# Laying out V in two halves, and issuing the weight loads of layers 2 to 5 from ScalarE

## The edit

The ten transfers of a tile's V are issued as two sets of five, each after its own half has been evacuated, and each with a semaphore of its own; ScalarE waits before it overwrites a half only for that half of the tile before. TensorE waits for both. The weights of layers 2 to 5 (eight transfers a layer) are issued from ScalarE, three at the end of one step and five at the end of the next. The last residual's two semaphores are made once for both calls.

```diff
-        v_moved = sem("v_moved")
-        V_MOVES, FFN_LOADS = 10 * 16, 4 * 16
+        v_moved = [sem(f"v_moved_{half}") for half in range(2)]
+        V_MOVES, FFN_LOADS = 5 * 16, 4 * 16
...
-            def move_v(i):
+            def move_v(i, half):
                 if not plan.whole(i):
                     return
                 s = i % 2
-                sp.wait_ge(v_evac, plan.of_key_half(i, 1))
+                sp.wait_ge(v_evac, plan.of_key_half(i, half))
                 if i >= 2:
                     wait(sp, o_done, len(PARTS) * plan.wholes[i - 1])
-                for h in range(2):
-                    now, before, into = v_tok[:, s, h, :], ...
+                now, before, into = v_tok[:, s, half, :], ...
...
             load_rest_of_first_layers(sp)
             for i in range(plan.count):
-                move_v(i)
-                into, l = i - plan.starts[plan.layer[i]], plan.layer[i] + 1
-                if 2 <= l < DEPTH and into == 0:
-                    load_scales(sp, l)
-                    load_kv(sp, l)
-                    load_q(sp, l)
-                if 2 <= l < DEPTH and into == 2:
-                    load_wo(sp, l)
-                    load_ffn(sp, l)
+                move_v(i, 0)
+                move_v(i, 1)
...
                 if part == 0:
-                    pe.wait_ge(v_moved, V_MOVES * plan.wholes[i + 1])
+                    for moved in v_moved:
+                        pe.wait_ge(moved, V_MOVES * plan.wholes[i + 1])
...
             def evac_v(i, half):
                 act.wait_ge(v_full, plan.of_key_half(i, half))
-                wait(act, v_moved, V_MOVES * plan.wholes[i])
+                wait(act, v_moved[half], V_MOVES * plan.wholes[i])
...
                 square_k(i + 1, 0)
                 evac_o(i - 1, 0)
+                if 1 <= i <= plan.count and i - 1 in plan.starts and plan.layer[i - 1] + 1 in range(2, DEPTH):
+                    load_scales(act, plan.layer[i - 1] + 1)
+                    load_kv(act, plan.layer[i - 1] + 1)
+                    load_q(act, plan.layer[i - 1] + 1)
+                if 2 <= i <= plan.count + 1 and i - 2 in plan.starts and plan.layer[i - 2] + 1 in range(2, DEPTH):
+                    load_wo(act, plan.layer[i - 2] + 1)
+                    load_ffn(act, plan.layer[i - 2] + 1)
```

More of the change, by code:

```diff
@@ L252, in layernorm_to_columns, with add_half_of_columns @@
             block.gpsimd(gpsimd)
-def add_half_of_columns(nc, base, xT, ident, psum, name, first):
+def add_half_of_columns(nc, base, xT, ident, psum, half_turned, half_added, before, first):
     with ExitStack() as ctx:
-        sem = lambda n: ctx.enter_context(nc.semaphore(f"{name}_{n}"))
-        turned, added = sem("turned"), sem("added")
         block = ctx.enter_context(nc.Block())
@@ L267, in _ @@
                 nc.tensor.transpose(psum[:, k, 0:P], xT[:, c:c + P], ident[:])
-                nc.tensor.transpose(psum[:, k, P:2 * P], xT[:, c + 1:c + 1 + P], ident[:]).then_inc(turned, 1)
+                nc.tensor.transpose(psum[:, k, P:2 * P], xT[:, c + 1:c + 1 + P], ident[:]).then_inc(half_turned, 1)
         @block.vector
@@ L272, in _ @@
             for k, t in enumerate(tiles):
-                dve.wait_ge(turned, k + 1)
+                dve.wait_ge(half_turned, before + k + 1)
                 row = base[:, t, :].rearrange("p (s d) -> p s d", s=2)
                 halves = psum[:, k, 0:3 * P].rearrange("p (s d) -> p s d", s=2)[:, :, 0:64]
-                dve.scalar_tensor_tensor(row, halves, 0.5, row, ALU.mult, ALU.add).then_inc(added, 1)
+                dve.scalar_tensor_tensor(row, halves, 0.5, row, ALU.mult, ALU.add).then_inc(half_added, 1)
 class Plan:
@@ L451, in by_head, with load_kv @@
             return ap.rearrange("p (h d) -> p h d", d=DHEAD)
-        def load_kv(sp, l):
+        def load_kv(eng, l):
             if l >= 2:
[L455 to L459, removed]
+                eng.wait_ge(k_full, plan.of_key_half(plan.starts[l - 1] - 1, 1))
+                eng.wait_ge(v_full, plan.of_key_half(plan.starts[l - 1] - 1, 1))
+            eng.dma_start(w_qkv[:, l % 2, INNER:], dram["Wqkv"][l][:, INNER:]).then_inc(kv_loaded[l % 2], 16)
@@ L460, in load_q, with load_scales @@
+        def load_q(eng, l):
             if l >= 2:
-                sp.wait_ge(q_full, plan.of_half(plan.starts[l - 1] - 1, 1))
-            sp.dma_start(w_qkv[:, l % 2, :INNER], dram["Wqkv"][l][:, :INNER]).then_inc(q_loaded[l % 2], 16)
-        def load_scales(sp, l):
+                eng.wait_ge(q_full, plan.of_half(plan.starts[l - 1] - 1, 1))
+            eng.dma_start(w_qkv[:, l % 2, :INNER], dram["Wqkv"][l][:, :INNER]).then_inc(q_loaded[l % 2], 16)
+        def load_scales(eng, l):
             if l >= 2:
-                sp.wait_ge(tables_done, plan.starts[l - 1])
-            sp.dma_start(qk_scales[:, l % 2, :], dram["qk_scales"][l]).then_inc(scales_loaded[l % 2], 16)
@@ L469, in load_wo @@
-        def load_wo(sp, l):
+                eng.wait_ge(tables_done, plan.starts[l - 1])
+            eng.dma_start(qk_scales[:, l % 2, :], dram["qk_scales"][l]).then_inc(scales_loaded[l % 2], 16)
+        def load_wo(eng, l):
             if l >= 2:
-                sp.wait_ge(tenant_full, plan.number_of("WO", plan.starts[l - 1] - 1) + 1)
-            sp.dma_start(w_o[:, l % 2, :, :], dram["Wo"][l].rearrange("(j p) n -> p j n", p=P)).then_inc(wo_loaded[l % 2], 16)
-        def load_ffn(sp, l):
+                eng.wait_ge(tenant_full, plan.number_of("WO", plan.starts[l - 1] - 1) + 1)
+            eng.dma_start(w_o[:, l % 2, :, :], dram["Wo"][l].rearrange("(j p) n -> p j n", p=P)).then_inc(wo_loaded[l % 2], 16)
@@ L475, in load_ffn @@
+        def load_ffn(eng, l):
             if l >= 2:
[L476 to L480, removed]
+                eng.wait_ge(x2_done, plan.last_group(l - 2) + 1)
+            eng.dma_start(w_1[:, l % 2, :], dram["W1"][l]).then_inc(ffn_loaded[l % 2], 16)
+            eng.dma_start(w_2[:, l % 2, 0:2, :], dram["W2"][l, 0:2 * P, :].rearrange("(j p) n -> p j n", p=P)).then_inc(ffn_loaded[l % 2], 16)
+            eng.dma_start(w_2[0:FFB[2], l % 2, 2, :], dram["W2"][l, 2 * P:FF, :]).then_inc(ffn_loaded[l % 2], 16)
+            eng.dma_start(ffn_cols[:, l % 2, :], dram["ffn_cols"][l]).then_inc(ffn_loaded[l % 2], 16)
@@ L517, in move_v @@
                 s = i % 2
-                sp.wait_ge(v_evac, plan.of_key_half(i, 1))
+                sp.wait_ge(v_evac, plan.of_key_half(i, half))
                 if i >= 2:
                     wait(sp, o_done, len(PARTS) * plan.wholes[i - 1])
-                for h in range(2):
[L522 to L527, removed]
+                now, before, into = v_tok[:, s, half, :], v_tok[:, 1 - s, half, :], v_win[64 * half:64 * half + 64, s, :, half, :]
+                own = 0 if s == 0 else WINDOW
+                sp.dma_start(into[own:own + WINDOW, 0, :], now[0:WINDOW, :]).then_inc(v_moved[half], 16)
+                sp.dma_start(into[WINDOW - own:2 * WINDOW - own, 0, :], before[P - WINDOW:P, :]).then_inc(v_moved[half], 16)
+                for b in range(1, BLOCKS):
+                    sp.dma_start(into[:, b, :], now[WINDOW * (b - 1):WINDOW * (b + 1), :]).then_inc(v_moved[half], 16)
             load_rest_of_first_layers(sp)
             for i in range(plan.count):
-                move_v(i)
-                into, l = i - plan.starts[plan.layer[i]], plan.layer[i] + 1
-                if 2 <= l < DEPTH and into == 0:
-                    load_scales(sp, l)
-                    load_kv(sp, l)
-                    load_q(sp, l)
-                if 2 <= l < DEPTH and into == 2:
-                    load_wo(sp, l)
-                    load_ffn(sp, l)
+                move_v(i, 0)
+                move_v(i, 1)
         @block.tensor
@@ L1402, in macaron @@
         psum = ctx.enter_context(nc.psum_tensor("psum", [P, 8, 512], FP32))
-        x_arrived, tables_arrived, others_arrived, stored, cleared = (
-            ctx.enter_context(nc.semaphore(n)) for n in ("x_arrived", "tables_arrived", "others_arrived", "stored", "cleared"))
+        x_arrived, tables_arrived, others_arrived, stored, cleared, half_turned, half_added = (
+            ctx.enter_context(nc.semaphore(n)) for n in ("x_arrived", "tables_arrived", "others_arrived", "stored", "cleared", "half_turned", "half_added"))
         OTHERS = [n for n in const if n not in ("ident", "tables")]
@@ L1433, in macaron @@
         stack(nc, dram, const, base, xT, psum, "f1", Plan("first"), load_constants, constants_loaded)
-        add_half_of_columns(nc, base, xT, const["ident"], psum, "r1", TILES - LAYER_TILES["attention"][0])
+        add_half_of_columns(nc, base, xT, const["ident"], psum, half_turned, half_added, 0, TILES - LAYER_TILES["attention"][0])
         layernorm_to_columns(nc, base, xT, const["ident"], psum, "ln2", TILES - LAYER_TILES["attention"][0])
@@ L1437, in macaron @@
         stack(nc, dram, const, base, xT, psum, "f2", Plan("second"))
```

(2 more changed lines are left out.)

## The program it belongs to

```python
x = x + 0.5 * _L0_ffn_ref(_layernorm(x), ...)      # six layers of the loop below
x = x + _L0_attn_ref(_layernorm(x), Wq, Wk, Wv, Wo)  # 16 heads of 8, window 32, causal
x = x + 0.5 * _L0_ffn_ref(_layernorm(x), ...)      # the same six layers

# _L0_ffn_ref: DEPTH 6, HEADS 16, DIM_HEAD 64, WINDOW 32, INNER 1024, DIM_INNER 341
for i in range(DEPTH):
    x = attn_layer(shift_tokens(x), Wqkv[i], q_scale[i], k_scale[i], Wo[i]) + x
    x = ffn_layer(shift_tokens(x), ln_g[i], ln_b[i], W1[i], b1[i], W2[i], b2[i]) + x
# attn_layer: q, k l2-normalised and rotated; each block of 32 queries attends to its own
# and the previous block of keys; softmax; out @ Wo.  ffn_layer: layernorm, W1, a * gelu(gate), W2.
```

## Baseline

| what | value |
|---|---|
| time, three runs | 1144.39, 1184.78, 1189.20 us |
| profiled execution | 1142.58 us; span of its slowest core 1140.7 us (all eight: 1131.2 to 1140.7) |
| granted TensorE clock, mean by core | 0.956 to 0.969 |
| PE busy | 959.9 us (84%) |
| GpSimd (POOL) busy | 798.9 us (70%) |
| VectorE (DVE) busy | 786.3 us (69%) |
| ScalarE (ACT) busy | 693.8 us (61%) |
| L776 (V, ACT) | 98 times, 602 ns each; 92.1 us idle before it |
| L636 (turning the probabilities, PE) | 62.0 us idle before it |

### One profiled run, no edit

The page is one execution under the profiler, slowest core; times in us unless marked ns, Lnnn a source line. Parts: engine busy times, 40 slices in busy tenths (PEclk is TensorE's granted clock), DMA queues, the critical chain, the costliest instruction groups (busy, mean ns, idle before and its releaser), DMA issues. The chain is left out here.

```text
span 1140.7 us, 29544 instructions; the slowest of 8 cores (1131.2 to 1140.7 us)
## 1 busy us (share of the span) xinstructions
PE 959.9 (84%) x10507; PEld 663.6 (58%) x10554; DVE 786.3 (69%) x1649; ACT 693.8 (61%) x1307; POOL 798.9 (70%) x1720
## 2 busy tenths in 40 slices
PE   1799989899998988699988586488989998899886
PEld 0366666666666665466666465256666666566664
DVE  6477877777777766577776435667777776777763
ACT  1366667666766666566666364256766666666763
POOL 4887787777877777787776032687777776877870
PEclk9899999999999999999999888699999999999998
DMA  4711232314223233121212001511233424333220
GB/s 123 214 39 43 74 99 65 88 39 137 76 53 95 66 106 107 39 76 44 72 39 70 7 2 62 162 48 40 64 111 86 126 77 121 90 99 79 74 60 25
DMA packets 59912, 88.28 MB, mean 77 GB/s; under 512 B 10876, under 2 KB 30584, under 8 KB 58232
## 3 DMA queue, kind: packets, MB, share of 16 engines
q1 hardware_dynamic: 59768, 86.39, 27.6%
HBM read 36.10 MB, written 0.20 MB: 32 GB/s over the span
## 5 line engine op out<-in xcount | busy, mean ns | idle before, releaser
L559 PE MATMUL psum<-f_w_qkv,xT 128*128 128x512 f32 x580 | 314.5, 629 | 8.5 <-DVE f_crossed L869 3.5
L1061 POOL TENSOR_TENSOR f_qk<-f_straight,f_rnorm 128x512 f32<-128x512 f32 x192 | 196.5, 1045 | 0.2
L768 ACT ACTIVATE f_squares<-psum 128x512 f32<-128x512 f32 x98 | 58.6, 598 | 147.6 <-PE psum L559 147.6
L867 DVE TENSOR_TENSOR f_straight<-psum,f_turn_tables 128x512 f32<-128x512 f32 x192 | 130.5, 680 | 18.8 <-ACT f_squares L768 13.9
L1049 POOL TENSOR_TENSOR f_straight<-f_straight,f_crossed 128x512 f32<-128x512 f32 x98 | 124.8, 1273 | 15.0 <-DVE f_crossed L869 14.5
L869 DVE TENSOR_TENSOR f_crossed<-psum,f_turn_tables 128x512 f32<-128x512 f32 x192 | 130.4, 679 | 0.0
L793 ACT ACTIVATE f_kT<-psum 64x512 f32<-64x512 f32 x196 | 115.5, 589 | 20.5 <-PE psum L627 17.5
L1043 POOL TENSOR_TENSOR f_straight<-f_straight,f_crossed 128x512 f32<-128x512 f32 x94 | 119.3, 1269 | 1.2 <-DVE f_crossed L869 1.1
L776 ACT ACTIVATE f_v_tok<-psum 128x512 f32<-128x512 f32 x98 | 59.0, 602 | 92.1 <-DMA f_v_win<-f_v_tok 88.7
L636 PE MATMUL psum<-ident,f_probs 128*128 128x128 f32 x376 | 61.3, 286 | 62.0 <-DVE f_hidden L983 59.9
L559 PEld LDWEIGHTS psum<-f_w_qkv,xT 128*128 128x128 f32 x580 | 91.8, 197 | 34.7 <-issue 21.9
(11 more groups left out here) (136 smaller groups left out, 1988.8 us busy)
## 6 DMA issues: line engine op xcount, KB each, us to landing
f_v_win<-f_v_tok SPq DMA_DIRECT2D x282, 130.0 KB, 2.4
f_w_qkv<-in_Wqkv SPq DMA_DIRECT2D x12, 1024.0 KB, 6.4
f_v_win<-f_v_tok SPq DMA_DIRECT2D x188, 65.0 KB, 2.0
f_w_qkv<-in_Wqkv SPq DMA_DIRECT2D x12, 512.0 KB, 7.2
f_w_o<-in_Wo SPq DMA_DIRECT2D x12, 512.0 KB, 5.3
f_w<-in_W SPq DMA_DIRECT2D x12, 341.0 KB
f_qk_scales<-in_qk_scales SPq DMA_DIRECT2D x12, 128.0 KB, 3.9
f_w<-in_W SPq DMA_DIRECT2D x12, 128.0 KB
```

Source lines behind the costliest of these rows:

```text
L559: nc.tensor.matmul(psum[:, "qkv".index(what), :], xT[:, column(t):column(t) + P], w_qkv[:, l % 2, at:at + 512], start=True, stop=True).the ...
L867: dve.tensor_tensor(by_head(straight[:, c, :]), by_head(bank), cos.unsqueeze(1).broadcast_to([P, 8, DHEAD]), ALU.mult)
L1061: return pool.tensor_tensor(by_head(qk[:, c, :]), by_head(straight[:, c, :]), spread(rnorm[:, at:at + 8], [P, 8, DHEAD]), ALU.mult)
```

## Measured

Run time went down by 4.9%.

The changed kernel takes 1090.66 us (median of four runs, 1089.39 to 1091.0). Its ratio to the kernel before is 0.9514, with a 95% interval of 0.9487 to 0.9542: about 56 us of 1144 are gone.

A forecast was written before the change was run, and what follows sets the result against it. TensorE, busy for 84% of the span, was taken to bound the steps of the two stacks. From 1144 us, 51 us of its wait go and 22 us of ScalarE's weight issues come: 1115 us, range 1092 to 1148 us.

The forecast's parts named there:

- The mechanism: ScalarE's 88.7 us wait for the previous tile's V transfers, before V's evacuation, makes TensorE's 59.9 us wait for gated hidden columns.
- I take 85% of it, 51 us: Of TensorE's 59.9 us wait for the gated hidden columns, 51 us go; GpSimd's and VectorE's chains close up behind.
- 22 us reach TensorE: Weight issues on ScalarE, 0.53 us each, add 34 us in eight layers; after slack and catching up, 22 us delay TensorE.
- The sum: Kernel time: 1144 us less 51 us of TensorE's wait, plus 22 us from ScalarE's weight issues, gives 1115 us.
- The first half's transfers start almost a step earlier: V's first five transfers start almost a step earlier, and ScalarE asks only for them, removing its 88.7 us DMA wait.
- All weights still arrive long before their use: Weight loads moved to ScalarE still arrive long before they are used; no time was added for late weights.

## Looking back

### Why the prediction was right in its direction and too small

**The main cause of the measured outcome.** ScalarE stood for 88.7 us in 42 steps before it evacuated V, because one semaphore made it wait for all ten of the previous tile's transfers where only five of them belong to the half that it overwrites. The exponentials and GELUs behind it in its order came late, and TensorE waited 59.9 us for what they feed. With a semaphore for each half the first wait is gone and the second is 1.1 us. V's halves alone, with the weights issued as before, take 1080.9 us, a ratio of 0.9452 [0.9431, 0.9473] to the kernel before. The rest of the change costs 7 to 10 us, and the whole is at 1090.66 us, 0.9514 [0.9487, 0.9542].

**The mechanism (a wait of ScalarE on V's transfers makes TensorE's wait): right.** Each is gone with the other. Over the eight cores of the kernel before they also go together: ScalarE waits 78.9 us and TensorE 50.6 us on the core with the shortest waits, 88.7 and 59.9 us on the one with the longest, which is the slowest core.

**"I take 85% of it, 51 us": right for TensorE's idle time, too small for the time.** The reasoning was that GpSimd's and VectorE's chains would close up behind TensorE. Of 59.9 us, 58.8 went. The other chains took some of it back: TensorE's wait for VectorE's attention residual rose from 4.1 us to 11.7 us with the halves alone. In all, TensorE's idle time fell from about 173.5 us (47 matmuls are missing from the record of before and show as 7.3 us of idle time, here counted as work) to 1079.2 - 956.0 = 123.2 us, by 50 us, which is 84% of 59.9. But the halves alone gave (1 - 0.9452) x 1144 = 63 us, 61.5 us between the spans of the slowest cores. The rest is TensorE's busy time, which the sum took as fixed: it fell from about 967 to 956.0 us, and from 963.8 to 954.4 us in the median of the cores with a full record. Why it fell is not shown; the median granted clock of the cores is 0.963 in both. GpSimd, 74% busy with the halves alone, did not become the pace: its own wait for the layernorm's moments, the slack in its loop, shrank from 113.8 to 89.9 us and is not used up.

**"22 us reach TensorE" from ScalarE's issues: mis-sized, this is the step that failed most.** Measured by time it is 7 us (by the ratios with and without the weights on ScalarE) to 10 us (by the medians); by TensorE's wait for the evacuation of the output, 8.3 us in 11 times. The price per issue was about right: 0.36 to 0.66 us where five were timed, 0.53 forecast. The overlap was not: the first issue runs beside the activation ahead of it, so that five issues delay the next activation by 2.03 us, and TensorE by 1.01 us only; the eight such places make up 7.2 of the 8.3 us. The eight places with three issues make up the other 1.1 us, and at the first of them the product with Wo that follows has no wait at all. ScalarE's idle time before the evacuations of the output is 37.5 us against 16.2 us with the halves alone: 21.3 us, where 34 us were forecast, and 8.3 us of it were felt. One step of the kernel before had shown 0.50 us of slack there, and it was taken for all; 2.03 - 1.01 = 1 us is what the trace after bears out.

**The sum.** 51 - 22 = 29 us were forecast, 63 - 7 = 56 us are what the ratios give. Both terms erred to the same side, the gain because TensorE's busy time was not in it and the cost because most of the issue time is hidden, and the time, 1090.66 us, lies 1.3 us below the range of 1092 to 1148 us.

**"The first half's transfers start almost a step earlier": true, and not what gives the gain.** With the early start taken away and the weights on SyncE at their old places the kernel took 1081.09 and 1081.49 us, with no wait for a transfer. The separate semaphore is enough in an ordinary step, since the last five transfers alone cost 3 us of issue and the mean wait was 88.7 / 42 = 2.1 us. The early start with the single semaphore was not run.

**"All weights still arrive long before their use": true (no wait of TensorE for a weight transfer stands in its list), and it missed what they do on the way.** The new moment of the weight loads is a bad one: just ahead of a tile's V transfers. With the weights moved alone the kernel took 1195.84 us, a ratio of 1.046, and with SyncE issuing them at those moments it took 1199.59 us, 1.0478. So ScalarE as the issuer is not needed to explain that; the moment is. In a layer start of the first of these runs the DMA engines were 98% busy while V's transfers were in flight. Over the whole runs the wait for V's transfers rose from 88.7 to 114.0 and 124.4 us. The Trainium skill, "DMA: Bandwidth & Descriptors", section "Issuing engines are not separate DMA queues", says that transfers issued from different engines end up on the same 16 DMA engines and interleave; these two runs agree: transfers on SyncE's queue are held up by loads on ScalarE's as by loads on their own, with ratios whose intervals overlap. In the whole change the collision is harmless. In one layer start of its trace the first half's transfers are all issued by 158.1 us and the weights from 164.2 us on; the second half's, issued from 166.7 to 170.1 us while the DMA engines are 99% busy, are not asked for until 187.2 us. That is what the early start is worth: with it taken away and the weights left on ScalarE, seven waits of 22.8 us in all came back and the kernel took 1111.68 us.

What stays open: with both kinds of wait gone TensorE still idles over 120 us of its span, 36 us of it in the two layernorms that open the stacks. How the cost of the weights on ScalarE divides between issue time and traffic was not run apart. The traces speak for the issues: in the median of the cores with a full record TensorE's idle time is 123.2 us with the halves alone and 131.8 us in the whole change, its busy time the same within 1 us, and its wait for ScalarE's evacuation of the output is 6.4 to 8.5 us by core. The third part of the change, two semaphores made once for both residuals, was not run apart either; TensorE's wait at that place is 2.2 us before and after.

### What to carry to other kernels

When an engine waits on a transfer before it overwrites a buffer, count what it waits for against what it overwrites: one semaphore for ten transfers made it wait for five of the other half. The kernel's text allows a finer cut, which no run here tried: of each half's five transfers only the second, which takes the last 32 rows of the tile before, reads the buffer that is overwritten next. Change the two halves of such an edit one at a time, since here one gives 63 us and the other costs 7 to 10, or 52 if it stands alone. A bulk load is not free because it arrives in time: issued just ahead of the small transfers that somebody waits for, it cost 52 us with the single semaphore; issued behind them, with two semaphores, it brought no such wait. Issue it behind them where the order is free.

### What the runs showed of the hardware

- Transfers of 65 or 130 KB land in 2.4 us in the median, in every run here. In the two runs in which the single semaphore was kept and 1.5 MB of weights were issued just ahead of them, they took up to 7.4 us (weights issued by ScalarE) and 9.1 us (by SyncE), as long as a weight load itself (1 MB in 7.6 and 7.5 us in the median). In the kernel before the longest was 4.6 us, in the changed one 7.7 us, on which nobody waited.
- A long stall costs TensorE twice. In the run with the weights moved alone it stood from 184.6 to 191.2 us; meanwhile the granted clock fell from 1.00 to 0.50, the lower of its two levels, and it was 1.00 again from 196 us on. Over that run TensorE's busy time for the same work rose by 20 us in the median of the cores with a full record, over a third of the 52 us lost. By windows of 2 us, busy time times the missing share of the clock adds up to 24 us in the kernel before and 44 us in that run (medians of eight cores; an estimate), so the clock accounts for that rise.
- A DMA issue on ScalarE begins while the activation ahead of it still runs: both start at 184.05 us in the timeline after. Five issues in a row took 2.6 us.
